# The edge stage with its loops over groups of nine tiles written out on five engines

**Profile.** One profiled execution on the slowest core, in us unless ns is written; L12 is line 12 of the kernel. 1 busy time (PEld: TensorE's weight loads), 2 busy tenths in 40 slices (PEclk: granted clock), 3 DMA queues, 4 the chain that ended last, 5 costly groups with the idle time before them and its releaser, 6 DMA issues.

```text
span 780.3 us, 7417 instructions
## 1 busy us (share of the span) xinstructions
PE 669.7 (86%) x2182; PEld 355.0 (45%) x2182; DVE 496.3 (64%) x1116; ACT 185.0 (24%) x311; POOL 190.5 (24%) x291
## 2 busy tenths in 40 slices
PE   2969989996948999969878988649989999999795
PEld 1524445552314557453465347524434555555442
DVE  5147776899851899426554535333279999999346
ACT  3010134010000110031561045340024444444111
POOL 2000000011100010000261025202128888887000
PEclk9989999998988997969899796559999999999998
DMA  9978748969989866520080000112217777776000
GB/s 263 289 181 241 177 110 201 255 225 262 369 311 221 246 214 230 215 94 1 0 367 11 0 0 1 41 31 90 72 36 204 215 223 215 216 213 197 0 13 28
DMA packets 30583, 122.47 MB, mean 157 GB/s; under 512 B 8911, under 2 KB 13383, under 8 KB 21719
## 3 DMA queue, kind: packets, MB, share of 16 engines
q1 hardware_dynamic: 18199, 64.32, 28.9%
q0 software_dynamic: 12352, 57.74, 23.7%
HBM read 120.48 MB, written 1.57 MB: 156 GB/s over the span
## 4 chain that ended last, share of the span: by engine, by line
PE 56%; DVE 15%; DMA 12%; issue 8%; ACT 4%; POOL 3%; DVEq 0%; SPq 0%; POOLq 0%; ACTq 0%
PE ps L1110 28%; PE ps L1148 10%; PE ps L1318 7%; DMA mixm<-basis_p_dram 5%; DMA node<-nodes_scratch,idx 4%; DVE mixm L749 4%; PE ps L1421 2%; DMA mixm<-basis_d_dram 2%; DVE node L1057 2%; PE ps L1116 1%; PE ps L1440 1%; POOL mats L473 1%; PE ps L1127 1%; DVE node L809 1%; DVE m_lo L1048 1%
## 5 line engine op out<-in xcount | busy, mean ns | idle before, releaser
L1148 PE MATMUL ps<-mixm,spread 120*128 120x512 f32 x256 | 121.9, 627 | 27.6 <-DMA mixm<-basis_p_dram 27.6
L749 DVE SCALAR_TENSOR_TENSOR mixm<-mixm,mixc 128x1024 f32<-128x1024 f32 x116 | 139.6, 1278 | 3.0 <-DMA mixm<-basis_d_dram 3.0
L1421 PE MATMUL ps<-w1b,node 128*128 128x512 f32 x198 | 102.5, 602 | 2.8 <-issue 2.8
L498 POOL DMA_INDIRECT node<-nodes_scratch,idx x99 | 95.8, 967 | 15.9 <-issue 7.5
L676 ACT ACTIVATE m_hi<-node 128x512 fp32r<-128x512 f32 x99 | 62.5, 631 | 134.4 <-DVE node L1057 128.7
L1148 PEld LDWEIGHTS ps<-mixm,spread 120*128 120x128 f32 x256 | 50.3, 201 | 88.6 <-issue 69.7
L461 POOL DMA_DIRECT2D mixm<-basis_d_dram x30 | 16.4, 549 | 274.4 <-DVE mixm L749 274.2
L473 POOL TENSOR_TENSOR mats<-mats 128x1152 f32<-128x1152 f32 x16 | 41.7, 2618 | 156.0 <-ACT mats L628 156.0
L1057 DVE TENSOR_TENSOR node<-node,ps 128x512 f32<-128x512 f32 x99 | 67.6, 682 | 10.0 <-DMA node<-nodes_scratch,idx 5.5
L1048 DVE SCALAR_TENSOR_TENSOR m_lo<-node,m_hi 128x512 fp32r<-128x512 f32 x99 | 67.9, 686 | 0.0
L1440 PE MATMUL ps<-m_hi,oh_r 128*96 128x512 f32 x99 | 62.3, 629 | 4.1 <-ACT mixm L666 2.4
(11 more groups left out here) (209 smaller groups left out, 796.0 us busy)
## 6 DMA issues: line engine op xcount, KB each, us to landing
mixm<-basis_p_dram SPq DMA_DIRECT2D x32, 960.0 KB, 10.6
mixm<-basis_d_dram POOLq DMA_DIRECT2D x30, 1024.0 KB, 6.7
node<-edge_attr_dram SPq DMA_DIRECT2D x33, 192.0 KB, 3.2
mixm<-ga_w_dram SPq DMA_DIRECT2D x2, 2048.0 KB, 18.8
mixm<-w_hh_dram SPq DMA_DIRECT2D x1, 3072.0 KB, 11.4
mixm<-w_ih_dram SPq DMA_DIRECT2D x1, 3072.0 KB, 18.3
node<-roots_dram SPq DMA_DIRECT2D x1, 2048.0 KB, 12.2
mixm<-ga_w1T_dram SPq DMA_DIRECT2D x1, 2048.0 KB, 9.3
```

What stands on the lines that cost most here:

```text
L498: nc.gpsimd.indirect_dma_start(out=got[:, q, :], out_offset=None, in_=nodes_dram, in_offset=bass.IndirectOffsetOnAxis(ap=idx[:, q // LC, q ...
L749: nc.vector.scalar_tensor_tensor(out=acc, in0=basis, scalar=scale, in1=acc, op0=ALU.mult, op1=ALU.add).then_inc(mix_done, 1)
L1148: ins = nc.tensor.matmul(bank[6 + n % 2], spread[0:KP, b // PB, 60 - ROWS * j:188 - ROWS * j], ring_p[0:KP, b % PS, m * F:(m + 1) * F], st ...
L1421: nc.tensor.matmul(bank[4 + q % 3], ea[:, q // LC, cols(q % LC)], w1b[:], start=True, stop=True).then_inc(pre_mm, 1)
```

**Old kernel.**

| quantity | before |
|---|---|
| median of 3 runs | 790.6 us |
| the profiled execution, its own time | 782.16 us |
| its span in the trace | 780.3 us |
| PE busy, whole span | 669.7 us (86%) |
| DVE busy, whole span | 496.3 us (64%) |
| POOL busy, whole span | 190.5 us (24%) |
| granted TensorE clock, mean of the span | 0.908 |
| load of indices in the edge stage, issue to landing (median) | 3.4 us |
| instruction queues in the edge stage (585 to 720 us) | 2 packets, 0.03 MB |

**Task.**

```
m_in = jnp.concatenate([h[src], edge_attr], axis=1)
m = jax.nn.relu(m_in @ W1.T + b1) @ W2.T + b2
agg = jax.ops.segment_sum(m, dst, num_segments=h.shape[0])
```

**Patch.** On SyncE, GpSimd, ScalarE, VectorE and TensorE the hardware loop over groups is replaced, in the path of windows, by a Python loop, so that the instructions of all 11 groups stand in the program one after the other. Semaphore values, columns and DRAM addresses then are constants. The work of a tile, its order, its buffers and its waits stay. In the general path ScalarE, VectorE and TensorE keep a hardware loop (ScalarE's now begins at group 1 instead of 2); SyncE and GpSimd have no separate general path.

```diff
@@ SyncE, GpSimd
-            with sp.Fori(1, ET // LB) as i:
+            for i in range(1, ET // LB):
                 edges(i, False)
...
-            with pool.Fori(1, ET // LB) as i:
+            for i in range(1, ET // LB):
                 gathers(i, False)
@@ ScalarE
-            def all_upper(width):
-                upper(0, True, width)
-                upper(1, False, width)
-                with act.Fori(2, ET // LB) as i:
-                    upper(i, False, width)
-                if width == WIN:
-                    window_out(ET // LB - 1)
+            def upper_all():
+                upper(0, True, N)
+                with act.Fori(1, ET // LB) as i:
+                    upper(i, False, N)
+
+            def upper_windows():
+                for i in range(ET // LB):
+                    upper(i, i == 0, WIN)
+                window_out(ET // LB - 1)
@@ VectorE
-            def all_messages(width):
-                messages(0, True, width)
+            with dve.If(strays > 0):
+                messages(0, True, N)
                 with dve.Fori(1, ET // LB) as i:
-                    messages(i, False, width)
-
-            with dve.If(strays > 0):
-                all_messages(N)
+                    messages(i, False, N)
             with dve.Else():
-                all_messages(WIN)
+                for i in range(ET // LB):
+                    messages(i, i == 0, WIN)
@@ TensorE
-                turn(0, True)
-                with pe.Fori(1, ET // LB) as i:
-                    turn(i, False)
+                for i in range(ET // LB):
+                    turn(i, i == 0)
```

More of the change, by code:

```diff
@@ L676, in upper @@
                     nc.scalar.activation(m_hi[:, q % 3, :], got[:, q, :], ACT.Relu).then_inc(hi_ok, 1)
-            def all_upper(width):
-                upper(0, True, width)
-                upper(1, False, width)
-                with act.Fori(2, ET // LB) as i:
-                    upper(i, False, width)
-                if width == WIN:
-                    window_out(ET // LB - 1)
+            def upper_all():
[6 more added lines that the diff above has]
+                window_out(ET // LB - 1)
             strays = act.value_load(outside_i[0:1, 0:1])
             with act.If(strays > 0):
-                all_upper(N)
+                upper_all()
             with act.Else():
-                all_upper(WIN)
+                upper_windows()
             for t in range(NT):
```

**Outcome.** New time over old: 1.0286, so slower.

The changed kernel took 804.88 us, the median of ten runs (796.96 to 811.8); beside it the kernel before took 786.89 us (777.82 to 805.19). The ratio is 1.0286, with a 95% interval of 1.0235 to 1.0337: slower.

The account below looks back on a forecast made before the run. The prediction took the edge stage as bound by three nearly level engines; ten group edges at 0.2 us give 2 us, and 2 to 3 us saved from 790.6 makes 788 us, between 777 and 796.

Parts of the forecast that it names:

- three engines that run nearly level: Edge stage's bound: its last ten groups take 132.18 us, TensorE busy for 128.25 and VectorE for 124.17.
- the gathers as a thing that stays as it is: Edge stage: gathers, which now and then hold VectorE up, were to stay unchanged; no time was given for them.
- takes away no work of a tile: Edge stage: only branch, register sums and run-time offsets go, hidden inside groups; at most about 5 us to win.
- a late fetch: Edge stage: ten groups each wait 3.4 us for instructions, 34 us, giving about 825 us; slower by over 2%, chance 0.07.
- the 0.3% that was forecast: Whole kernel: a saving of 2 to 3 us, less than the 16 us by which earlier runs differ.
- the reason given for the saving: Edges between groups: loop costs show there, 0.2 us each on VectorE, so ten edges give 2 us, perhaps somewhat more.
- The 1.58 us: VectorE at the edge between two groups: that tile took 1.58 us instead of 1.38, 0.2 us more.
- 1.38 us, the pace taken for VectorE: VectorE inside the edge stage's loop: 1.38 us a tile, 124.2 us for 90 tiles.

**Why the prediction was wrong.**

**What bounds the stage.** The prediction was 788 us, between 777 and 796; the kernel took 804.88. It spoke of three engines that run nearly level but gave a pace for two, TensorE (1.32 us a tile and 0.86 a group) and VectorE (1.38 us a tile), and took the gathers as a thing that stays as it is. GpSimd, busy 118.6 of the 142.7 us from the tenth gather to the last window copy, got no term. That is the step that failed. GpSimd issues one gather at a time, with a mark ahead of each, a small instruction on a 128x1 tile that carries a wait; ahead of every third gather stand two. In the kernel before the gathers were 1.527 us apart, which is already more than TensorE's 1.42 us a tile (12.7 us for a group of nine), and GpSimd hardly ever waited: the next mark began 0.997 us after a gather's start in the mean, 0.97 us at least. After the change the gathers were 1.790 us apart, which is 23.3 of the 23.6 us by which this stretch grew, and GpSimd's gathers and marks, 10.9% of the chain of waits from 592 to 718 us before, were 81.4% of it.

**What the change removes.** The prediction held that the change takes away no work of a tile and removes the branch, the register sums and the offsets, so that it can only save, but for a late fetch. On GpSimd it was not: with GpSimd's loop alone written out the kernel took 807.5 us, 1.0307 of before. With the other four written out and GpSimd's loop left as it was, the kernel took 782.6 us, 0.9953 of the kernel before (0.9915 to 0.999), near the 0.3% that was forecast; but the reason given for the saving does not hold, and the likeness is luck. The 1.58 us that the prediction took for VectorE's step between two groups is the step from the eighth tile of a group to its ninth (652.38 to 653.96); the step over the edge behind it took 1.51 us. Over the ten groups of the kernel before the ten steps over an edge took 1.52 us in the mean and the others 1.51, so no cost stood at the edges; with the four loops written out the edges took 1.55 us. And 1.38 us, the pace taken for VectorE, is that of its least steps, not of the loop.

**The main cause.** GpSimd's written-out program waits on constants. In that form it takes at least 0.98 us from the start of the first of two marks in a row to the gather behind them, where the register instructions of the loop let it take 0.61; and its marks, 0.20 us by themselves, fall 49 times in 120 under VectorE's low-part instruction, which reads two tiles of SBUF, and last until that ends, up to 0.75 us, where in the loop 17 in 120 did. By the trace the pairs have 10.5 us of the 23.3, the single marks 9.1 and the gathers 3.7. Three runs carry it. With GpSimd written out but its waits computed by register instructions, the kernel took 783.12 us (ratio 0.9962), the pair 0.61 us at least, and 18 marks of 120 were held: the form of the waits alone decides both the pair and how often marks are held. With constant waits, but the low-part instruction's second operand read from PSUM, no mark was held, the pair kept 0.98 us, and the kernel took 784.78 us (ratio 0.9984). With the mark a memset, which reads nothing, no mark was held either, and the kernel took 778.7 us (ratio 0.9897). So the slow pair without holds, gathers 1.556 us apart, cost no measured time. What the holds alone cost was not measured, as the last two runs take away the holds that the kernel before had, too. With one mark in place of each pair, and marks still held 26 times in 90, the time was that of before (ratio 0.9996), but there GpSimd also had three instructions a group less to do.

The Trainium skill has the hold in "SBUF — State Buffer", section "Who interferes with whom": a VectorE instruction with two SBUF inputs contends with a GpSimd instruction that reads SBUF, not with one that only writes it, and the second to issue is blocked until the first is done. This case agrees on which instructions contend: all 49 long marks ended 0.04 or 0.05 us after the instruction they met, a memset took 0.11 us under the same instruction, and with one SBUF input the hold was gone. Which of the two issued first cannot be read from the recorded starts: held marks began from 0.38 us behind the instruction's start to 0.16 us ahead of it.

**The rival that was named.** The prediction's strongest way to a slower kernel was a late fetch of long programs, at 3.4 us for each of ten groups, 34 us in all. The sign was the one that came, the cause was not: GpSimd written out with register instructions is a longer stream still, and ran at the loop's pace; and in the changed kernel no stall of that length stands in a group, but many of 0.1 to 0.5 us. "Advanced Engine Details and Errata" of the Trainium skill, section "ISA Cache", gives lines of 256 instructions. A stop at such a line does not make the loss: the longest distance between two gathers of the changed kernel is 2.99 us, once in 89, and 2.85 us in the kernel before.

**After the stage.** The prediction had no term for the clock. In the changed kernel TensorE waited for VectorE ahead of its last scatters (the multiplications by the one-hot matrix), and its granted clock fell to 0.50, its level of 1.2 GHz; the table by stretch (from, to and length in us, then busy time of PE, PEld, DVE, ACT and POOL, granted clock, DMA share, GB/s):

```profile
736.50:739.50 3.00, 1.77 (x6) 0.49 (x4) 2.62 (x6) 1.11 (x2) 0.02 (x1) 1.00 0.39 126
739.50:742.50 3.00, 2.12 (x5) 0.89 (x4) 1.52 (x4) 0.63 (x1) 0.00 (x0) 0.67 0.00 0
742.50:745.50 3.00, 2.36 (x10) 2.08 (x11) 0.00 (x0) 1.86 (x2) 0.00 (x0) 0.50 0.00 0
...
754.50:757.50 3.00, 3.00 (x11) 1.79 (x10) 1.03 (x2) 0.00 (x0) 0.00 (x0) 1.00 0.00 0
```

PE was busy 1.77 of 3.00 us ahead of the fall, with idle times of 1.05 and 0.86 us between its last scatters. In the kernel before, the matching stretch:

```profile
721.30:724.30 3.00, 2.23 (x7) 0.73 (x6) 2.22 (x5) 0.75 (x2) 0.00 (x0) 1.00 0.01 3
724.30:727.30 3.00, 2.01 (x12) 1.27 (x12) 0.30 (x1) 1.86 (x2) 0.00 (x0) 1.00 0.00 0
```

Behind the last window copy, the tail's rows, before and after:

```profile
724.32:780.30 55.98, 43.76 (x116) 20.86 (x116) 24.61 (x38) 6.92 (x8) 0.00 (x0) 0.96 0.04 14
742.51:802.80 60.29, 48.08 (x116) 23.09 (x116) 24.59 (x38) 6.92 (x8) 0.00 (x0) 0.87 0.04 13
```

The same 116 matmuls took 48.08 us instead of 43.76, which is the 4.3 us by which the tail grew.

**What stays open.** Why a pair of marks with constant waits holds the next gather back 0.37 us longer was not shown; only that the form of the waits decides it. The trace has a separate wait instruction behind each mark in that form, but a single mark with one behind it took no longer to its gather (0.35 us at least in both), so that its mere presence does not explain the pair. That before the change the marks so often begin just as the low-part instruction ends is seen, but why the engines fall into that step, and out of it when a pair is longer, is argued from the timelines alone.

**What to carry to other kernels.**

Before a loop is written out, find the pace of every engine in it, the one that only issues transfers too, by the distance between its starts, and count how much of it is waiting; an engine that seems idle in the whole kernel (GpSimd, 24%) can be the slowest one in the stage. Write loops out engine by engine and time each: here four engines together gained at most 1% and the fifth lost 3%. Where GpSimd carries waits on small instructions, let them only write, as a memset does, when VectorE works with two SBUF operands beside it: with that one line the written-out kernel went from 1.0286 to 0.9897 of the kernel before.

**What the runs showed of the hardware that was not expected.**

A GpSimd instruction of 0.20 us on one element a partition lasted up to 0.75 us when it met a VectorE instruction that has both inputs in SBUF, and always until 0.04 or 0.05 us after that one's end (49 of 49). Gathers, 0.96 us as a rule, took up to 1.49 us when such an instruction ran across their start; the 12 over 1.1 us ended 0.83 or 0.84 us after its end. With the second input in PSUM none of 90 gathers was over 1.1 us.

Constants in place of register values made GpSimd's sequence of two waiting instructions and a gather slower, 0.98 instead of 0.61 us at least; a straight program of the same work that kept the registers had 0.61.
